# A graph layer's second product, looped bank by bank or row block by row block

## The diff under test

In stage two's fast path, `dense` now runs one third (one bank) through all 8 blocks of input columns before it begins the next. The aggregates, turns and sums that stood between blocks of `k` now stand between the thirds or inside the third one.

```diff
-                def dense(s, u, ks):
+                def dense(s, u, i, ks=range(KH)):
+
                     for k in ks:
-                        if k % 4 == 0:
+                        if i == 0 and k % 4 == 0:
                             pe.wait_ge(relu_hi, 2 * (s.T + u) + 1 + k // 4)
                             pe.wait_ge(relu_lo, 2 * (s.T + u) + 1 + k // 4)
-                        if 0 < k < KH - 1:
-                            three([bank[5 + i][:, 0:W3] for i in range(3)], hT[u], (w2_hi, w2_lo), k, KH - 1, thirds)
-                            continue
-                        for i in range(3):
-                            if k == 0:
-                                wait(pe, h2_done, 3 * (s.T + u - 1) + i + 1)
-                            ins = three([bank[5 + i][:, 0:W3]], hT[u], (w2_hi, w2_lo), k, KH - 1, [thirds[i]])
-                            if k == KH - 1:
-                                ins.then_inc(dense_done, 1)
+                        if k == 0:
+                            wait(pe, h2_done, 3 * (s.T + u - 1) + i + 1)
+                        ins = three([bank[5 + i][:, 0:W3]], hT[u], (w2_hi, w2_lo), k, KH - 1, [thirds[i]])
+                        if k == KH - 1:
+                            ins.then_inc(dense_done, 1)
...
                     for u in s.us:
-                        dense(s, u, range(KH))
+                        for i in range(3):
+                            dense(s, u, i)
...
                         s, n = pair_of(q, 0), pair_of(q + 1, 0)
-                        dense(s, 0, (0, 1))
+                        dense(s, 0, 0)
                         if 1 in s.us:
                             aggregate(s, 1)
-                        dense(s, 0, (2,))
                         if n:
                             turn_masked(n)
-                        dense(s, 0, (3,))
+                        dense(s, 0, 1)
                         if 1 in s.us:
                             turn_mixed(s, 1)
                         if n:
                             turn_onehot(n)
-                        dense(s, 0, (4, 5))
+                        dense(s, 0, 2, range(0, 4))
                         if n:
                             target_values(n)
-                        dense(s, 0, (6, 7))
+                        dense(s, 0, 2, range(4, KH))
+                        if 1 in s.us:
+                            dense(s, 1, 0)
                         if n:
                             sum_weights(n)
                         if 1 in s.us:
-                            dense(s, 1, (0, 1, 2))
+                            dense(s, 1, 1)
                         if n:
                             aggregate(n, 0)
                         if 1 in s.us:
-                            dense(s, 1, (3, 4))
+                            dense(s, 1, 2, range(0, 3))
                         if n:
                             turn_mixed(n, 0)
                         if 1 in s.us:
-                            dense(s, 1, (5, 6, 7))
+                            dense(s, 1, 2, range(3, KH))
```

## The computation

```python
def gat_conv(x, src, dst, W, a_src, a_dst, bias):
    h = (x @ W).reshape(n, H, C)                    # H = 4, C = 256
    al_s = jnp.einsum('nhc,hc->nh', h, a_src)
    al_d = jnp.einsum('nhc,hc->nh', h, a_dst)
    e = jax.nn.leaky_relu(al_s[src] + al_d[dst], NEG_SLOPE)
    emax = jax.ops.segment_max(e, dst, num_segments=n)
    w = jnp.exp(e - emax[dst])
    denom = jax.ops.segment_sum(w, dst, num_segments=n)
    alpha = w / denom[dst]
    out = jax.ops.segment_sum(h[src] * alpha[:, :, None], dst, num_segments=n)
    return out.reshape(n, H * C) + bias

h = jax.nn.relu(gat_conv(layernorm(x), src, dst, W1, a_src1, a_dst1, b1))
h = jax.nn.relu(gat_conv(h, src, dst, W2, a_src2, a_dst2, b2))
x = x + h @ Wfc + bfc                               # then x + ffn(layernorm(x))
```

## Baseline

| what | value |
|---|---|
| median of 3 runs | 3215.2 us (3211.81 to 3219.32) |
| profiled execution: its own time, its span | 3217.63 us, 3215.9 us |
| TensorE busy, share of the span | 2860.0 us, 89% |
| VectorE busy | 2194.1 us, 68% |
| ScalarE busy | 1340.5 us, 42% |
| stage two, first to last product | 644.0 to 1795.1 us |
| TensorE busy from 1300 to 1500 us | 195.10 of 200 us, at full granted clock |
| VectorE busy from 1300 to 1500 us | 136.57 of 200 us |
| one mixing step of VectorE (L1389), mean | 476 ns, four to a tile |

### One profiled run, no edit

The page is one execution under the profiler, slowest core; times in us unless marked ns, Lnnn a source line. Parts: engine busy times, 40 slices in busy tenths (PEclk is TensorE's granted clock), DMA queues, the critical chain, the costliest instruction groups (busy, mean ns, idle before and its releaser), DMA issues. The chain is left out here.

```text
span 3215.9 us, 49937 instructions
## 1 busy us (share of the span) xinstructions
PE 2860.0 (89%) x17562; PEld 2644.2 (82%) x17563; DVE 2194.1 (68%) x5917; ACT 1340.5 (42%) x2787; POOL 927.8 (29%) x1381
## 2 busy tenths in 40 slices
PE   5899399699999999999999488998998989989987
PEld 5899399599999999999999477777777777777776
DVE  5756275266666666666666377777777877787774
ACT  1222023233333333333333256565565665665653
POOL 1377647210101010101010133433333334333331
PEclk8999799799999999999999699999999999999999
DMA  6444234433333332333231343543544545445431
GB/s 208 136 133 128 60 113 129 158 109 112 106 107 114 112 107 104 116 111 108 103 117 65 124 115 105 140 125 112 139 118 119 146 105 138 126 111 139 120 99 42
DMA packets 153110, 376.25 MB, mean 117 GB/s; under 512 B 37318, under 2 KB 37318, under 8 KB 152847
## 3 DMA queue, kind: packets, MB, share of 16 engines
q1 hardware_dynamic: 87966, 247.71, 22.3%
q0 software_dynamic: 64880, 125.18, 16.3%
HBM read 269.83 MB, written 104.45 MB: 116 GB/s over the span
## 5 line engine op out<-in xcount | busy, mean ns | idle before, releaser
L1719 ACT ACTIVATE hT_hi<-banks 128x512 fp32r<-128x512 f32 x316 | 172.0, 595 | 638.8 <-PE banks L734 638.7
L1389 DVE SCALAR_TENSOR_TENSOR mixed<-banks,small_f,mixed 128x256 f32<-128x256 f32 x632 | 261.6, 476 | 246.5 <-PE banks L725 246.5
L638 PE MATMUL banks<-w_hi,hT_lo 128*128 128x344 f32 x1264 | 328.1, 320 | 0.0
L638 PE MATMUL banks<-w_hi,hT_hi 128*128 128x344 f32 x1264 | 327.0, 320 | 0.0
L638 PE MATMUL banks<-w_lo,hT_hi 128*128 128x344 f32 x1264 | 327.0, 320 | 0.0
L1703 ACT ACTIVATE T<-HG,small_f 128x256 f32<-128x256 f32 x632 | 265.4, 497 | 122.5 <-DVE small_f L1359 119.0
L540 POOL DMA_INDIRECT HG<-table,slot_meta x158 | 158.5, 1003 | 448.5 <-DVE mixed L1381 402.1
L534 POOL DMA_INDIRECT G<-table,slot_meta x80 | 82.7, 1034 | 670.1 <-DVE GS_lo L1343 582.3
L638 PE MATMUL bank<-wfc_hi,hT_hi 128*128 128x512 f32 x632 | 255.8, 405 | 2.7 <-DVE hT_lo L1397 2.0
L1397 DVE SCALAR_TENSOR_TENSOR hT_lo<-banks,hT_hi 128x512 fp32r<-128x512 f32 x316 | 202.1, 681 | 72.0 <-ACT hT_hi L1719 71.9
L638 PE MATMUL bank<-wfc_hi,hT_lo 128*128 128x512 f32 x632 | 248.8, 394 | 0.0
(11 more groups left out here) (244 smaller groups left out, 7847.0 us busy)
## 6 DMA issues: line engine op xcount, KB each, us to landing
HG<-table SPq DMA_DIRECT2D x78, 1032.0 KB
table<-rowa SPq DMA_DIRECT2D x79, 516.0 KB, 3.3
table<-rowb SPq DMA_DIRECT2D x79, 516.0 KB, 3.4
x<-bfc_bc POOLq DMA_DIRECT2D x79, 256.0 KB, 3.7
x<-fb_twice POOLq DMA_DIRECT2D x79, 256.0 KB, 6.6
xa<-in_x SPq DMA_DIRECT2D x39, 512.0 KB, 4.9
x<-in_x SPq DMA_DIRECT2D x78, 256.0 KB, 3.3
out<-outb SPq DMA_DIRECT2D x78, 256.0 KB, 2.2
```

What stands on the lines that cost most here:

```text
L638: ins = pe.matmul(o, l[:, k, :], r[:, k, a:z], start=(k == 0 and i == 0), stop=(k == last and i == 2), skip_group_check=True)
L1389: v.scalar_tensor_tensor(mixed[u][:, cols], bank[banks + h // 2][:, (h % 2) * C:(h % 2 + 1) * C], m.rden[:, u, h:h + 1], mixed[u][:, cols] ...
L1719: act.activation(hT[u][0][:, 4 * half:4 * half + 4, :].rearrange("p k n -> p (k n)"), bank[3 + half], ACT.Relu).then_inc(relu_hi, 1)
```

## Forecast, written ahead of the run

The prediction took TensorE as stage two's limit, waiting for VectorE to empty bank 5. The gap's growth of 1.9 us a pair, times 39, gave 74 us, to 3289 us, with 3262 to 3306 us in 8 of 10 cases.

## Measured

The changed kernel takes 3311.05 us (median of 4 runs, 3308.75 to 3316.28) against 3214.88 us before (4 runs), a ratio of 1.03 with a 95% interval of 1.0282 to 1.0318. It is slower by 96 us. The forecast was 3289 us with a range up to 3306 us.

The account below looks back on a forecast made before the run.

Parts of the forecast that it names:

- the bound is TensorE, and its repeated wait the take-out of bank 5: Stage two: TensorE is the limit; its only repeated wait is 26.9 us (38 times) for VectorE to empty bank 5.
- the early finish of bank 5 brings nothing, as VectorE's order is fixed: Bank 5 finishes 48 products before the block's end, but VectorE still empties it after the next pair's lower half and blend.
- the gap grows from 0.9 to 2.8 us, 1.9 us a pair: At each pair's end, 15 products instead of 27 beside a 6.14 us chain: 12 x 0.16 = 1.9 us more idle.
- the other seams hold, but for a few tenths at the turn after the aggregate: Elsewhere in the pair nothing is lost; 9 products (1.4 us) cover four mixing steps, a few tenths lost at most.
- the time would be 3180 us if VectorE could take bank 5 out ahead of the blend: Strongest opposite case: the 0.9 us gap a pair vanishes, 3215 - 35 = 3180 us; faster by over 0.2% given 0.04.
- the sum is the gap alone, at the clock of before: Whole kernel: only the longer gap at pair ends counted, 39 x 1.9 = 74 us, with products every 0.16 us.

## Review

### Why the prediction was right in its direction and too small

The kernel became slower by 96 us (3214.88 to 3311.05 us), where 74 us were forecast. The main cause is a wait of TensorE for bank 5 at the end of each pair of row blocks: VectorE empties that bank only behind a chain of some 6 us that begins with TensorE's turn (transposition) of the mixed rows, and the change left 15 products of 0.16 us beside this chain where 27 had stood. That made 71 of the 98 us that the stage of the second product lost in the profiled execution; the other 27 us are stretches at half clock that the longer gaps brought. With the take-out of bank 5 moved ahead in VectorE's order, and nothing else, the kernel took 3181.13 us instead of 3311.05.

- **That the bound is TensorE, and its repeated wait the take-out of bank 5:** right. The wait grew from 26.9 us to 94.0 us, 38 times each, and no other wait of TensorE in stage two came to over 3 us.
- **That the early finish of bank 5 brings nothing, as VectorE's order is fixed:** right. In the changed kernel the take-out stood behind the lower half (1306.58) and the blend (1307.78, 1309.36) and began at 1310.57; since the bank was complete TensorE had issued 48 products, a sum of weights, an aggregation and a turn, and had then stood idle for most of the gap. The Trainium skill, "TensorE: Matmul & The Clock Gate", section "Architectural detail: the array is 16× 32×32, not 1× 128×128", says that VectorE's queue is strictly first in, first out. The traces agree: it was idle 0.36 us just before the lower half with that take-out open behind it.
- **That the gap grows from 0.9 to 2.8 us, 1.9 us a pair:** the size nearly held. From last product to first, less one step of 0.16 us, the gap went from 0.87 to 2.62 us, 1.75 us more. The turn ahead of it took 1.15 us instead of 1.03, so that a pair went from 29.20 to 31.06 us, 1.86 us more. Times 38 waits that is 71 us. The forecast had 74, as it counted all 39 ends of pairs, and the last one has no such wait. With all other work put back to its old places among the products, still bank by bank, the kernel took 3213.14 us.
- **That the other seams hold, but for a few tenths at the turn after the aggregate:** right. The sum of weights came later and VectorE waited 78.6 us for it, but TensorE did not. The turn lost 0.1 us a pair.
- **That the time would be 3180 us if VectorE could take bank 5 out ahead of the blend:** this other way did not come, but its price was right. It took one step moved ahead in VectorE's order, and then 3181.13 us.
- **That the sum is the gap alone, at the clock of before:** this is the step that failed, a term left out. The forecast reckoned TensorE at its pace of 0.16 us a product. At 17 of the 38 gaps of 2.6 us the granted clock fell to its lower level, inside the gap or up to 1.5 us after it, and the products came every 0.29 us for some 3.4 us, once for 6.8. A pair with it took 32.4 us or more instead of 31.06, 27 us in all. With the gap filled by unused products no such stretch was left and the kernel took 3289.28 us, which is what the forecast had for the gap alone.
- **The range, 3262 to 3306 us:** it left 17 us above the sum, and the stretches at low clock cost more than that. So it ended 5 us too low.

The Trainium skill, "TensorE: Matmul & The Clock Gate", section "Why this matters for your kernels", advises against idle gaps of TensorE between bursts of matmuls, but only against longer ones than here, since they bring it back to the lower clock. The traces agree on the effect and differ on the length: gaps of 2.6 us already brought it in 17 of 38 cases, at 27 us in a stage of 1249 us, and the measurement decides. Gaps of 0.9 us showed none.

### What to carry to other kernels

Finishing a result earlier frees nothing while the engine that takes it away stands in a fixed order that was made for the old time. Move the take-out with it: here the same change with that one step of VectorE moved ahead took 3181.13 us against 3215.74 us before, a gain of 1.1%; the change alone lost 3%. When turns and sums are spread anew over an engine's long run of products, count the products that stand behind each hand-over, against the chain that it starts on the other engines. And where a forecast lengthens TensorE's idle gaps, add a term for the clock after them.

### What the runs showed of the hardware

- An idle gap of 2.6 us was enough for the granted clock to fall to 1.2 GHz, in 17 cases of 38 with nearly the same gap. In 11 of them the fall came 1.2 to 1.5 us after work had begun again, so that the first products behind the gap still ran at full pace. In the other 6 it came 0.4 to 0.7 us before, inside the gap (both by the granted clock in the trace). The cases stand in order: three gaps in a row with a fall (once four), then four without, and so on. That order speaks against chance, but what decides was not tried.
- Filling a gap with products whose result nobody uses gave back 22 us (3311.05 to 3289.28 us, by medians of different sets of runs, each beside the kernel before).
- 24 products in a row into one PSUM bank ran at the pace of products that change the bank each time: 0.16 us from start to start in both kernels, at full granted clock.
